# Three bias products per graph of the digcn stages become one product in the context

## The diff under test

The bias rows leave the projections. Instead three sums of each row of the undivided weights are made (left of the diagonal, on it, right of it), placed in three columns of a 45-column tile `sums` (high part twice, low part once), turned by TensorE, copied from PSUM by ScalarE into `sumsT`, and multiplied by the tile of bias rows in one product at the end of the context. VectorE gets one pass over `delta` for the sum below the diagonal; the diagonal's own pass becomes another instruction; ScalarE gets the copy, two differences, one product and two copies of three columns; GpSimd one low part. The setup gets one more load of the bias rows and four small VectorE operations.

```diff
     def project(pe, bank, m, c):
-        core.bias_product(pe, bank[:, 0:D], bias + m)
         for kt in range(KT):
             last = mm3(pe, bank[:, 0:D], [v[:, kt] for v in xT(c)],
-                       [w[:, kt] for w in weights[m]], False, kt == KT - 1)
+                       [w[:, kt] for w in weights[m]], kt == 0, kt == KT - 1)
...
     def scores_and_left(pe, c):
...
-            if kt == 0:
-                pe.matmul(left_of(c), core.pick[:, bias:bias + 1].to_broadcast([128, 128]), core.bias[:, :],
-                          start=False, stop=False)
...
     def projections(pe, K, c):
...
             project(pe, bR, 2, c).then_inc(S("hR_ps"), 1)
+        if is_live(K, c - 1):
+            pe.wait_ge(S("sums_lo"), T("sums_lo", K, c - 1))
+            pe.wait_ge(S("sumsT"), T("sumsT", K, c - 2))
+            pe.wait_ge(S("z"), T("z", K, c - 2))
+            pe.matmul(bC[0:BIAS_ROWS, 3 * N:4 * N], sums[:, :], core.turn[:, :], start=True, stop=True)\
+                .then_inc(S("sums_ps"), 1)
...
     def context(pe, K, c):
...
-            pe.wait_ge(S("z"), T("z", K, c - 2))
+            pe.wait_ge(S("sumsT"), T("sumsT", K, c - 1))
             mm3(pe, bC[:, 0:D], [v[:, 0] for v in eTs], [v[:, (c - 1) % 2] for v in hL], True, False)
-            mm3(pe, bC[:, 0:D], [v[:, 1] for v in eTs], [v[:, (c - 1) % 2] for v in hR], False, True)\
+            mm3(pe, bC[:, 0:D], [v[:, 1] for v in eTs], [v[:, (c - 1) % 2] for v in hR], False, False)
+            pe.matmul(bC[:, 0:D], sumsT[0:BIAS_ROWS, :], core.bias[0:BIAS_ROWS, :], start=False, stop=True)\
                 .then_inc(S("ctx"), 1)
...
     def scalar_right(act, K, c):
         if is_live(K, c):
             act.wait_ge(S("hR_ps"), T("hR_ps", K, c))
             act.activation(hR[0][:, c % 2], bR[:, 0:D], ACT.Copy).then_inc(S("hR_hi"), 1)
+        if is_live(K, c - 1):
+            act.wait_ge(S("sums_ps"), T("sums_ps", K, c - 1))
+            act.wait_ge(S("ctx"), T("ctx", K, c - 2))
+            act.activation(sumsT[0:BIAS_ROWS, :], bC[0:BIAS_ROWS, 3 * N:4 * N], ACT.Copy).then_inc(S("sumsT"), 1)
+        if is_live(K, c):
+            act.wait_ge(S("diag"), T("diag", K, c, per=2, extra=-1))
+            act.activation(col(c, DG), col(c, SD), ACT.Copy, scale=col(c, RI)).then_inc(S("row_sums"), 1)
...
+    def scalar_sums(act, K, c):
+
+        if is_live(K, c):
+            act.activation(col(c, PART), col(c, SD), ACT.Identity, bias=col(c, DS), scale=-1.0).then_inc(S("row_sums"), 1)
+            act.wait_ge(S("row_sums"), T("row_sums", K, c, per=3, extra=-1))
+            act.wait_ge(S("diag"), T("diag", K, c, per=2))
+            act.activation(col(c, SL), col(c, SR), ACT.Identity, bias=col(c, PART), scale=-1.0).then_inc(S("row_sums"), 1)
...
+            for row in (bias, LO_ROW + bias):
+                act.activation(sums[:, row:row + 3], col(c, SL, 3), ACT.Copy).then_inc(S("sums_hi"), 1)
...
     def gpsimd_weights(pool, K, c):
...
+            pool.wait_ge(S("sums_hi"), T("sums_hi", K, c - 1, per=2))
+            pool.tensor_tensor(sums[:, AGAIN_ROW + bias:AGAIN_ROW + bias + 3], col(c - 1, SL, 3),
+                               sums[:, bias:bias + 3].bitcast(fp32), ALU.subtract).then_inc(S("sums_lo"), 1)
...
     def vector_left(dve, K, c):
...
-            dve.tensor_tensor_reduce(out=dscr[:, :], in0=delta[:, c % 2], in1=core.ident[:, :],
-                                     scale=col(c, RI), scalar=0.0, op0=ALU.mult, op1=ALU.add,
-                                     accum_out=col(c, DG)).then_inc(S("diag"), 1)
+            dve.scalar_tensor_tensor(dscr[:, :], delta[:, c % 2], 1.0, core.ident[:, :], op0=ALU.mult,
+                                     op1=ALU.mult, accum_out=col(c, SD)).then_inc(S("diag"), 1)
...
     def vector_right(dve, K, c):
...
+        if is_live(K, c):
+            dve.wait_ge(S("diag"), T("diag", K, c, per=2, extra=-1))
+            dve.scalar_tensor_tensor(dscr[:, :], delta[:, c % 2], 1.0, core.lower[:, :], op0=ALU.mult,
+                                     op1=ALU.mult, accum_out=col(c, SR)).then_inc(S("diag"), 1)
```

More of the change, by code:

```diff
@@ L10 @@
 NB = 13
+AGAIN_ROW = 13
 LO_ROW = 32
+BIAS_ROWS = LO_ROW + NB
 HEAD_STEPS = 4
@@ L86, in program @@
         core.bias_raw = here.beside().tile("bias_raw", [128, D])
-        d0 = digcn(core, None, 0, first, x_in, x_in, scratch[0], bias=0, gain=0, closing=True,
+        d0 = digcn(core, None, 0, first, x_in, x_in, scratch[0], bias=0, sums=core.sums[0], gain=0, closing=True,
                    banks=(bank[7], bank[1], bank[3], bank[2], bank[5], bank[4]))
@@ L93, in program @@
         late = (bank[0], bank[3], bank[1], bank[2], bank[5], bank[6])
-        d4 = digcn(core, e3, 4, last, scratch[3], None, scratch[4], bias=7, gain=0, closing=False, banks=late)
-        d5 = digcn(core, d4, 5, last, scratch[4], scratch[3], out, bias=10, gain=2, closing=True, banks=late)
+        d4 = digcn(core, e3, 4, last, scratch[3], None, scratch[4], bias=7, sums=core.sums[1], gain=0,
+                    closing=False, banks=late)
+        d5 = digcn(core, d4, 5, last, scratch[4], scratch[3], out, bias=10, sums=core.sums[2], gain=2,
+                    closing=True, banks=late)
         stages = [s.programs for s in (d0, a1, e2, e3, d4, d5)]
@@ L110, in _ @@
                 pe.wait_ge(core.sem("consts"), 8 + len(SCALARS))
-                pe.wait_ge(core.sem("bias_ready"), 2)
+                pe.wait_ge(core.sem("bias_ready"), 3 + len(core.sums))
                 run(pe, [s.tensor for s in stages])
@@ L186, in __init__ @@
         self.gain = sb("gain", [128, BO + 1, D])
+        self.sums = [sb(f"sums{i}", [128, BIAS_ROWS], fp32r) for i in range(3)]
+        self.turn = sb("turn", [128, N], fp32r)
         even = [weight_tiles(self.arena, f"even{m}", N if m == 0 else 0) for m in range(3)]
@@ L257, in setup_sync @@
     sp.wait_ge(core.sem("bias_clear"), 1)
-    for p in (0, LO_ROW):
+    for p in (0, AGAIN_ROW, LO_ROW):
         sp.dma_start(core.bias_raw[p:p + NB], core.bias_in).then_inc(core.sem("bias_loaded"), 16)
@@ L285, in setup_scalar @@
 def setup_scalar(core, act):
-    act.wait_ge(core.sem("bias_loaded"), 2 * 16)
+    act.wait_ge(core.sem("bias_loaded"), 3 * 16)
     act.activation(core.bias[:, :], core.bias_raw[:, :], ACT.Copy).then_inc(core.sem("bias_hi"), 1)
@@ L303, in setup_vector @@
         .then_inc(core.sem("bias_ready"), 1)
+    dve.tensor_scalar(core.turn[:, :], core.ident[:, :], 1.0, None, ALU.mult).then_inc(core.sem("bias_ready"), 1)
+    for sums in core.sums:
+        dve.tensor_scalar(sums[:, :], core.ident[:, 0:BIAS_ROWS], 0.0, None, ALU.mult).then_inc(core.sem("bias_ready"), 1)
     for m in range(WEIGHTS[0][1]):
@@ L455, in blocks_placed @@
         sp.wait_ge(core.sem("blocked_first" if first else "blocked"), 64 * (BLOCKED_FIRST if first else G - BLOCKED_FIRST))
-DigcnTiles = namedtuple("DigcnTiles", "xT32 hL hR selfp delta dscr eT eTs z t sm")
+DigcnTiles = namedtuple("DigcnTiles", "xT32 hL hR selfp delta dscr eT eTs z t sm sumsT")
 def digcn_tiles(arena, group):
@@ L474, in digcn_tiles, with digcn @@
     t = sb("t", [128, 2, D])
-    sm = sb("sm", [128, 2, 32])
-    return DigcnTiles(xT32, hL, hR, selfp, delta, dscr, eT, eTs, z, t, sm)
-def digcn(core, prev, n, tiles, x_src, res_src, dst, bias, gain, closing, banks):
+    sm = sb("sm", [128, 2, 36])
+    sumsT = sb("sumsT", [128, N], fp32r)
+    return DigcnTiles(xT32, hL, hR, selfp, delta, dscr, eT, eTs, z, t, sm, sumsT)
+def digcn(core, prev, n, tiles, x_src, res_src, dst, bias, sums, gain, closing, banks):
     ph = Phase(core, "d", prev, n, closing)
@@ L486, in digcn @@
     x, res, adj, y, o = core.x, core.res, core.adj, core.y, core.o
-    (xT32, hL, hR, selfp, delta, dscr, eT, eTs, z, t, sm) = tiles
+    (xT32, hL, hR, selfp, delta, dscr, eT, eTs, z, t, sm, sumsT) = tiles
     MX, NM, ES, DS, RS, RI, DG = range(7)
+    PART = 7
     ST, AG, VE, RSTD, NMR = 8, 14, 16, 17, 18
     ST2, AG2, VE2, RSTD2, NMR2 = 20, 26, 28, 29, 30
+    SL, SD, SR = 32, 33, 34
     def col(c, i, w=1):
@@ L642, in scalar_self @@
             act.wait_ge(S("self_ps"), T("self_ps", K, c))
-            act.wait_ge(S("diag"), T("diag", K, c))
+            act.wait_ge(S("row_sums"), T("row_sums", K, c, per=3, extra=-2))
             act.wait_ge(S("z"), T("z", K, c - 2))
             act.activation(selfp[:, c % 2], bH[:, 0:D], ACT.Copy, scale=col(c, DG)).then_inc(S("self"), 1)
+    def scalar_sums(act, K, c):
[4 more added lines that the diff above has]
+            act.activation(col(c, SL), col(c, SR), ACT.Identity, bias=col(c, PART), scale=-1.0).then_inc(S("row_sums"), 1)
+            act.wait_ge(S("row_sums"), T("row_sums", K, c, per=3))
+            act.wait_ge(S("sums_ps"), T("sums_ps", K, c - 1))
+            if isinstance(K, int) and K == 0 and c == 0 and n == 0:
+                act.wait_ge(core.sem("bias_ready"), 3 + len(core.sums))
+            for row in (bias, LO_ROW + bias):
```

(9 more changed lines are left out.)

## What the kernel has to compute

```python
u = h @ h.T / sqrt(d)
delta = softmax(u, -1) * adjacency
attn = delta / (sum(delta, -1) + 1e-10)
hl = h @ wl.T + b_l
hs = h @ ws.T + b_s
hr = h @ wr.T + b_r
ctx = (attn * upper) @ hl + diag(attn)[:, None] * hs + (attn * lower) @ hr
o = relu((ctx - mean) / sqrt(var + eps) * g + beta)
```

## Baseline

| | |
|---|---|
| median of 3 runs | 2865.74 us (2863.84 to 2865.77) |
| the profiled execution's own time | 2861.34 us |
| its span | 2859.6 us |
| TensorE busy | 2803.2 us, 98%, 20096 products |
| VectorE busy | 2306.5 us, 81% |
| GpSimd busy | 2093.5 us, 73% |
| ScalarE busy | 1668.8 us, 58% |
| granted TensorE clock, mean | 0.992 |
| bias products of L207 (all stages) | 512, mean 340 ns of one |
| weight loads of L419, mean of one | 189 ns |

### Its profile

One profiled execution on the slowest core, in us unless ns is written; L12 is line 12 of the kernel. 1 busy time (PEld: TensorE's weight loads), 2 busy tenths in 40 slices (PEclk: granted clock), 3 DMA queues, 4 the chain that ended last, 5 costly groups with the idle time before them and its releaser, 6 DMA issues. The chain is left out here.

```text
span 2859.6 us, 74581 instructions
## 1 busy us (share of the span) xinstructions
PE 2803.2 (98%) x20096; PEld 2671.0 (93%) x20096; DVE 2306.5 (81%) x8607; ACT 1668.8 (58%) x4603; POOL 2093.5 (73%) x3054
## 2 busy tenths in 40 slices
PE   7999998999999999999999999999999999999997
PEld 7999997999999998999999999998999999999997
DVE  6888886899999996777777888887777777888887
ACT  4655555888888885444444555554544445555554
POOL 5877775777676776777777888887766667777776
PEclk9999999999999999999999999999999999999998
DMA  6434343333333334333334444444222223333432
GB/s 157 95 93 95 93 96 71 98 81 73 79 73 79 73 77 105 77 82 79 81 78 128 109 107 109 110 105 100 66 66 67 66 64 81 94 95 94 95 94 70
DMA packets 821654, 254.22 MB, mean 89 GB/s; under 512 B 670090, under 2 KB 819364, under 8 KB 821412
## 3 DMA queue, kind: packets, MB, share of 16 engines
q1 hardware_dynamic: 821540, 252.87, 37.2%
HBM read 177.18 MB, written 79.69 MB: 90 GB/s over the span
## 5 line engine op out<-in xcount | busy, mean ns | idle before, releaser
L419 PE MATMUL bank<-even_hi 128*128 128x384 f32 (+1 forms) x1152 | 421.2, 366 | 17.3 <-POOL even_lo L654 16.1
L420 PE MATMUL bank<-even_lo,even_hi 128*128 128x384 f32 (+1 forms) x1152 | 411.2, 357 | 0.0
L421 PE MATMUL bank<-even_hi,even_lo 128*128 128x384 f32 (+1 forms) x1152 | 411.0, 357 | 0.0
L1434 POOL TENSOR_TENSOR e_attn<-e_attn,hs_attn 128x384 f32<-128x384 f32 x256 | 204.0, 828 | 134.0 <-DVE hs_attn L1463 134.0
L1372 ACT ACTIVATE e_attn<-a_attn,hs_attn 128x128 f32<-128x128 f32 x768 | 297.5, 395 | 0.6 <-DVE hs_attn L1474 0.6
L419 PEld LDWEIGHTS bank<-even_hi 128*128 128x128 f32 x1152 | 217.2, 189 | 40.9 <-issue 16.0
L421 PEld LDWEIGHTS bank<-even_hi,even_lo 128*128 128x128 f32 x1152 | 217.0, 188 | 16.8
L420 PEld LDWEIGHTS bank<-even_lo,even_hi 128*128 128x128 f32 x1152 | 217.4, 189 | 5.4
L419 PE MATMUL bank<-last_hi 128*128 128x384 f32 (+1 forms) x576 | 209.8, 364 | 0.0
L420 PE MATMUL bank<-last_lo,last_hi 128*128 128x384 f32 (+1 forms) x576 | 204.9, 356 | 0.0
L421 PE MATMUL bank<-last_hi,last_lo 128*128 128x384 f32 (+1 forms) x576 | 204.6, 355 | 0.0
(11 more groups left out here) (249 smaller groups left out, 10928.9 us busy)
## 6 DMA issues: line engine op xcount, KB each, us to landing
x<-scratch SPq DMA_DIRECT2D x1280, 48.0 KB, 2.3
scratch<-o SPq DMA_DIRECT2D x192, 192.0 KB, 2.3
res<-scratch SPq DMA_DIRECT2D x192, 192.0 KB, 2.4
adj<-adj SPq DMA_DIRECT2D x384, 64.0 KB, 2.0
scratch<-y SPq DMA_DIRECT2D x128, 192.0 KB, 1.9
x<-x SPq DMA_DIRECT2D x256, 48.0 KB, 2.3
res<-x SPq DMA_DIRECT2D x64, 192.0 KB, 2.4
out<-o SPq DMA_DIRECT2D x64, 192.0 KB, 1.9
```

Of the source, the lines that this page charges most:

```text
L419: pe.matmul(out, lhs[0], rhs[0], start=first, stop=False)
L420: pe.matmul(out, lhs[0], rhs[1], start=False, stop=False)
L421: return pe.matmul(out, lhs[1], rhs[0], start=False, stop=last)
L1434: pool.tensor_tensor(ee, ee, m[:, RK, part].unsqueeze(2).to_broadcast([128, KT, N]), ALU.mult)\
```

## Forecast, written ahead of the run

TensorE was taken to bound the digcn stages before, and a ring of waits through sumsT after. 128 x 0.06 + 64 x 0.2 = 20 us, less perhaps 2 us, made 18 us slower: 2884 us, range 2850 to 2906.

## Timing with the edit

The edit cost 2.9% of the run time.

The changed kernel took 2946.3 us (median of four runs, 2945.19 to 2950.38) against 2864.79 us before: a ratio of 1.0289, 95% interval 1.0271 to 1.0306. The change made the kernel 82 us slower. The prediction was 2884 us, with a range of 2850 to 2906 us.

What follows compares the result with a forecast made beforehand.

Steps and rivals of the forecast that it cites:

- TensorE alone would save 0.28 us per graph, 54 us in all.: TensorE, digcn stages: three bias products go (0.51 us), one comes plus a turning product (0.06 us); 54 us over 192 graphs.
- A ring through the turned sums closes and costs 0.06 us per graph in d0 and d5 and 0.2 us in d4, 18 us in all.: Digcn stages: context waits for sumsT, 0.85 us after the right projection's copy starts; 20 us, less perhaps 2 us.
- The product in the context costs 0.17 us, as one of the same width.: TensorE, context: the one new bias product costs what a removed one of the same width did, so the context grows 0.17 us.
- VectorE's added pass fits into its idle time.: VectorE's step in the digcn stages: the added pass fits into idle time, with no cost put down for it.
- The way to the other side that was named: Digcn stages: earlier scores or sumsT keep the wait from binding; TensorE's 54 us kept, 2812 us; faster by over 0.2%: 0.24.

## Afterwards

### Why the prediction had the direction right and the size wrong

The main cause of the 82 us is that the change takes the bound away from TensorE and gives it to rings of waits between the engines, which take 7.2 to 7.45 us per graph where TensorE alone took 6.95. The first ring is the one through the turned sums: the context waits for ScalarE's copy of them, which stands behind the inner norm and the right projection's copy, and VectorE's next step, which leads to that norm, begins with the weights that TensorE turns behind the context. The second runs over VectorE's added pass and GpSimd. Both are shown: with the sums turned and copied early, the pass moved and the bias product over 128 rows, the kernel took 2823.4 us, 40 us less than before; any single one of these edits left it at 2910.8 us or more.

- *TensorE alone would save 0.28 us per graph, 54 us in all.* Right as the work of 128-row products: with all three edits d4 and d5 took 6.65 and 6.67 us per graph in place of 6.95. The whole kernel gained only 40 us; d0 from its first to its last product that turns weights took 444.0 us against 444.9, since six of its opening graphs took 7.95 to 10.21 us. In these six TensorE's product that turns the sums waits for GpSimd's low part of them, 9.4 us in all; in GpSimd's step that part stands behind two pieces of the next stage's weights. No run moved it. The first graph of d4 took 15.19 us (9.35 before).
- *A ring through the turned sums closes and costs 0.06 us per graph in d0 and d5 and 0.2 us in d4, 18 us in all.* The ring was right: the context started 0.77 to 0.78 us behind the start of the right projection's copy in every steady step, where 0.85 us was forecast (the copy of the sums took 0.26 us where 0.32 was put down). With only this ring left (the pass moved, the product over 128 rows, the sums copied late) the kernel took 2879.3 us, 15.6 us above before. That this lies so near to 18 us is luck, as the parts miss both ways: d0 and d5 cost 0.13 to 0.14 us more, and d4, forecast as the dearest, 0.07 us less. For d4 the distance before was read from one step, 0.81 us; of its 44 middle steps only one in four has that, and the others 0.98 us, as here (timeline of the kernel before: start us, length us):

```profile
2145.87 0.47 ACT L629 ACTIVATE hRh_last<-bank 128x384 fp32r<-128x384 f32 x1
2146.85 0.33 PE L419 MATMUL bank<-hLh_last,eTh_last 128*128 128x384 f32 x1
```

  In d5 three of four steps have the 0.92 us that was read, and the fourth 0.57. With the means, 0.94 us in d4 and 0.84 in d5, and 0.78 us after, the same sum would give 0.03 us less in d4 and 0.07 us more in d5, an estimate with the right signs; what the rest is stays open.
- *The product in the context costs 0.17 us, as one of the same width.* This step failed. The product of the sums with the bias rows runs over 45 rows, and it opened a bubble: its weight load and the next product's began 0.25 and 0.18 us late, and from the product before it to the second one behind the product that turns the weights it took 1.03 us in place of 0.70. The 0.33 us lie in the ring. With the pass moved and the sums early, 45 rows in place of 128 cost 67 us (2890.5 against 2823.4). The product that turns the sums, 45 or 128 columns wide, had the same distances (0.06 us to the next product in both), so the rows make the difference. The Trainium skill's page "TensorEngine Tiling (Array Packing)", section "Key Properties", says that changing the tiling mode drains TensorE. The trace agrees with a drain, in weight loads that no longer run ahead: the load starts 0.01 us ahead of the 45-row product and 0.17 us ahead of the 128-row one. That the 45 rows are another tiling mode no run here shows by itself.
- *VectorE's added pass fits into its idle time.* This step failed too. A pass of its shape, the one on the diagonal, took 0.28 us beside no more than a one-column operation of GpSimd; this one started 0.06 us behind a GpSimd operation of 128x384, took 1.09 us and ended 0.15 us behind it. Moved behind the pass on the diagonal it took 0.29 us, and with the product over 128 rows in both kernels the move gave 31.5 us (2910.8 to 2879.3). The Trainium skill's page "SBUF — State Buffer", section "Who interferes with whom", says that a VectorE instruction with two inputs in SBUF and a GpSimd instruction that reads SBUF block each other, and whoever issues first keeps the ports. The trace agrees for the operations of 128x384, with the 1.09 us. Behind a one-column GpSimd operation of 0.63 us that had started 0.27 us earlier, the moved pass still took 0.29 us.

The two failed steps hide each other, which a single experiment misses. Moving the pass alone gave 5 us (2941.1), since the ring with the bubble in it was as long; the 128 rows alone gave 36 us (2910.8), mostly in d4, since in d0 and d5 the slow pass then held the step at 7.3 us; both together gave 67 us (2879.3). Of the 82 us, then, about 16 are the ring that was foreseen, less what TensorE saves, and 67 the product over 45 rows and the pass beside GpSimd, which were not.

The way to the other side that was named, a wait for the turned sums that does not bind and 2812 us, does not come from the copy alone: with the copy early alone the kernel took 2931.5 us, with the pass moved too 2890.5, and only with all three edits 2823.4. The copy early with 128 rows and the pass left in its place was not run; in the two kernels that had one of these and left the pass, d0 and d5 stayed at 7.3 us or more.

### What to carry to other kernels

When TensorE is dense and a change makes one of its products wait for something new, follow the wait around until it comes back to TensorE, and add up the ring; a saving on TensorE counts only down to the longest ring. Price a product by its shape and not by its columns alone, and a VectorE pass by what GpSimd does beside it and which of the two starts first. When two rings are of nearly the same length, undo both before a cause is ruled out.

### What the runs showed of the hardware

VectorE and GpSimd hold each other up both ways, the later one losing, where both work on tiles of 128 columns and more. With all three edits, VectorE's `y` (the residual sum) takes 0.56 us when it starts 0.02 us ahead of GpSimd's low part of the turned weights (L703), which then takes 1.13 us; one step on it starts 0.19 us behind, takes 0.96 us, and GpSimd's takes 0.73 us (timeline of d5):

```profile
2660.90 0.56 DVE L760 SCALAR_TENSOR_TENSOR y<-t_last,res 128x384 f32<-128x384 f32 x1
2660.92 1.13 POOL L703 TENSOR_TENSOR eTl_last<-eT_last,eTh_last 128x256 fp32r<-128x256 f32 x1
...
2667.47 0.73 POOL L703 TENSOR_TENSOR eTl_last<-eT_last,eTh_last 128x256 fp32r<-128x256 f32 x1
2667.66 0.96 DVE L760 SCALAR_TENSOR_TENSOR y<-t_last,res 128x384 f32<-128x384 f32 x1
```

Where only the pass below the diagonal is moved, it starts in d4 0.05 us ahead of GpSimd's product with the gain (L730); it keeps its 0.29 us, and GpSimd's operation takes 1.12 us, where it took 1.02 with the pass unmoved (timeline of d4):

```profile
2206.33 0.29 DVE L818 SCALAR_TENSOR_TENSOR dscr_last<-delta_last,lower 128x128 f32<-128x128 f32 x1
2206.38 1.12 POOL L730 TENSOR_TENSOR t_last<-t_last,gain 128x384 f32<-128x384 f32 x1 [0.59 <-ACT t_last L640]
```

In the changed kernel one graph in four of d5 took 7.73 us and the others 7.27 to 7.37; before, all four took 6.95. One step in four has VectorE idle for 0.22 and 0.25 us at two places, before and after alike. What makes these gaps was not tried; that a dense TensorE hid them and a ring does not fits both traces, but no run shows it by itself.
